# Layer 1's packed weights loaded and split in nine parts at the experts instead of twelve at the shared tiles, and two experts' weights loaded behind a tile's rows

### What does this kernel compute?

```python
def _expert(x, w1, b1, w3, b3, w2, b2):
    h = jax.nn.silu((x @ w1 + b1) * (x @ w3 + b3))
    return h @ w2 + b2
scores = jax.nn.softmax(xf @ gate_w.T, axis=-1)
_, idx = lax.top_k(scores + gate_b, 2)
w = jnp.take_along_axis(scores, idx, axis=-1)
rw = jnp.zeros((T, E)).at[jnp.arange(T)[:, None], idx].add(w)
h = jax.nn.silu((jnp.einsum('td,edh->teh', xf, w1) + b1) * (jnp.einsum('td,edh->teh', xf, w3) + b3))
y = jnp.einsum('te,ted->td', rw, jnp.einsum('teh,ehd->ted', h, w2) + b2)
out = y + _expert(xf, sw1, sb1, sw3, sb3, sw2, sb2)      # the shared expert
```

### Which lines change?

- The pack has nine parts (128 x 912 values, 456 KB) and no longer twelve (128 x 684, 342 KB). Part 0 is loaded at shared tile 7, part `e` at the start of routed expert `e`, ahead of its biases. Part `e - 1` is split after the first tile of expert `e`, the ninth in the first tile of the tail. The other shared tiles load and split nothing of the pack.
- `load_weights` is cut into `load_gate_up` (704 KB) and `load_down` (352 KB). For routed experts 1 and 2 the first was issued in tiles 1 and 5, with the rest right behind it, ahead of the tile's store. Now expert 1's biases and gate and up weights are issued in tile 2, its down weights in tile 3, expert 2's in tiles 5 and 6, each behind the store and the load of rows of that tile.

```diff
             def load_weights(e, u):
+                load_gate_up(e, u)
+                load_down(e, u)
+
+            def load_gate_up(e, u):
                 sp.dma_start(w13_32[:, u, :, :], ...)
+
+            def load_down(e, u):
                 sp.dma_start(w2_32[:, u, 0:2, :], ...)
                 sp.dma_start(w2_32[0:HT[2][1], u, 2, :], ...)
...
             def new_expert(e, u):        # SyncE
...
+                load_pack(e)
                 load_biases(e + 1, 1 - u)
                 sp.wait_ge(e_loaded.sem, e_loaded.at(e))
...
                 load_weights(e + 2, u)
...
-                load_pack(i)
                 load_turned(i + 3, i + 3 + (i + 3) // HEAD_TILES, i)
-                if is_int(i, 1):
-                    sp.wait_ge(b_loaded.sem, b_loaded.at(0))
-                    load_biases(1, 1)
-                    load_weights(1, 1)
-                if is_int(i, 5):
-                    sp.wait_ge(e_loaded.sem, e_loaded.at(0))
-                    load_weights(2, 0)
                 if before is not None:
                     store(i - 1, dram["y"], i - 1)
                     if i + 1 < HEAD_TILES - 1:
                         load_x1(i + 1, i + 1)
-                if is_int(i, HEAD_TILES - 1):
-                    load_pack(PACK_PARTS - 1)
+                if is_int(i, 2):
+                    sp.wait_ge(b_loaded.sem, b_loaded.at(0))
+                    load_biases(1, 1)
+                    load_gate_up(1, 1)
+                if is_int(i, 3):
+                    load_down(1, 1)
+                if is_int(i, 5):
+                    sp.wait_ge(e_loaded.sem, e_loaded.at(0))
+                    load_gate_up(2, 0)
+                if is_int(i, 6):
+                    load_down(2, 0)
+                if is_int(i, 7):
+                    load_pack(0)
...
             def tile(...):               # ScalarE; VectorE in the same way
-                if stage in (HEAD, TURN) and not is_int(i, 0):
-                    pack_part(i - 1)
-                elif stage in range(2):
-                    pack_part(HEAD_TILES - 1 + stage)
+                if is_int(stage, 0):
+                    pack_part(E)
...
             def after_first(e, u, first):
                 split_in(e + 1, 1 - u, 1, first)
+                if not is_int(e, 0):
+                    pack_part(e - 1)
...
-PACK_PARTS = HEAD_TILES + 1
+PACK_PARTS = E + 1
```

More of the change, by code:

```diff
@@ L1738, in tile @@
                     place(i)
[L1739 to L1743, removed]
+                if is_int(stage, 0):
+                    pack_part(E)
+                if stage == TAIL_TILES - 3:
                     first_sums(0)
```

### Where does the old version spend its time?

The page is one execution under the profiler, slowest core; times in us unless marked ns, Lnnn a source line. Parts: engine busy times, 40 slices in busy tenths (PEclk is TensorE's granted clock), DMA queues, the critical chain, the costliest instruction groups (busy, mean ns, idle before and its releaser), DMA issues. The chain is left out here.

```text
span 1238.2 us, 26768 instructions
## 1 busy us (share of the span) xinstructions
PE 1126.6 (91%) x8899; PEld 750.7 (61%) x8931; DVE 895.9 (72%) x2220; ACT 674.8 (55%) x1464; POOL 528.4 (43%) x743
## 2 busy tenths in 40 slices
PE   7799999999999888989999999879898898988998
PEld 3355555555555467879988888745364554635555
DVE  5878888887887867766666667658667585765866
ACT  2356556565565565656566666536445363553653
POOL 6443343333422259343444444225272543636324
PEclk9799999999999998999999999979998998999999
DMA  7457444535445136652324534422223121331212
GB/s 171 99 91 208 100 92 101 100 73 108 98 76 109 33 94 225 196 171 77 128 79 118 161 121 126 141 86 87 86 76 113 34 102 40 105 128 34 85 35 69
DMA packets 105044, 129.36 MB, mean 104 GB/s; under 512 B 14976, under 2 KB 92736, under 8 KB 103936
## 3 DMA queue, kind: packets, MB, share of 16 engines
q1 hardware_dynamic: 93712, 109.08, 33.0%
q0 software_dynamic: 6912, 18.88, 5.2%
q10 hardware_dynamic: 4336, 0.34, 0.3%
HBM read 84.70 MB, written 43.38 MB: 103 GB/s over the span
## 5 line engine op out<-in xcount | busy, mean ns | idle before, releaser
L594 ACT ACTIVATE p<-bank 128x384 f32<-128x384 f32 (+1 forms) x384 | 191.7, 531 | 183.4 <-PE bank L1070 135.6
L826 DVE TENSOR_REDUCE neg_max<-bank 128x1 f16<-128x384 f32 (+3 forms) x352 | 219.8, 641 | 64.5 <-PE bank L1058 55.5
L511 POOL TENSOR_SCALAR_AFFINE_SELECT p<-p 128x256 f32<-128x256 f32 x256 | 104.5, 412 | 232.2 <-ACT p L594 231.6
L1055 PE MATMUL bank<-k_stack,q_stack 96*128 96x384 f16 (+3 forms) x512 | 133.0, 312 | 22.9 <-DVE neg_max L826 13.6
L2121 POOL TENSOR_TENSOR up_lo<-up_sq,up_hi 128x512 f16<-128x512 f32 x32 | 43.9, 1398 | 159.5 <-ACT up_hi L2178 159.5
L181 PE MATMUL bank<-xT,pack_hi 128*128 128x512 f16 x208 | 85.1, 409 | 28.2 <-ACT l_sc L2182 24.3
L1531 POOL DMA_INDIRECT fetched<-xn_dram,token_now x80 | 80.8, 1010 | 42.9 <-POOL token_now L1527 29.9
L2132 POOL TENSOR_TENSOR he_lo<-he_sq,he_hi 128x512 f16<-128x512 f32 x64 | 79.8, 1269 | 36.7 <-ACT he_hi L2221 36.6
L1070 PE MATMUL bank<-q_stack,k_stack 97*128 97x512 f16 (+1 forms) x256 | 91.2, 359 | 3.7 <-ACT p L594 2.0
L1608 ACT ACTIVATE wqkv<-bank,b 128x256 f32<-128x256 f32 (+1 forms) x126 | 58.4, 468 | 53.2 <-PE bank L183 49.4
L1697 DVE TENSOR_TENSOR h_lo<-h,h_hi 128x256 f16<-128x256 f32 x159 | 68.0, 430 | 26.1 <-ACT h_hi L1617 19.9
(11 more groups left out here) (348 smaller groups left out, 3383.8 us busy)
## 6 DMA issues: line engine op xcount, KB each, us to landing
w_bc<-wT_dram SPq DMA_DIRECT2D x8, 2048.0 KB, 8.3
y_routed_dram<-y SPq DMA_DIRECT2D x37, 256.0 KB
w<-in_w SPq DMA_DIRECT2D x10, 704.0 KB
pack<-in_pack SPq DMA_DIRECT2D x12, 342.0 KB
xr<-in_x SPq DMA_DIRECT2D x8, 512.0 KB, 6.6
xn_dram<-xn SPq DMA_DIRECT2D x8, 512.0 KB, 3.0
qk_hi_dram<-qk_hi SPq DMA_DIRECT2D x16, 256.0 KB, 2.7
qk_lo_dram<-qk_lo SPq DMA_DIRECT2D x16, 256.0 KB, 2.8
```

The lines of the kernel that those rows point to most:

```text
L511: pool.affine_select(out=diagonal, in_=diagonal, pattern=[[0, 2], [1, P]], compare_op=ALU.is_ge, fill=0.0, base=0, channel_multiplier=-1). ...
L594: act.activation(p32[:, s // GH % 2, s % GH, cols], s_bank[n][:, 0:cols.stop - cols.start], ACT.Exp).then_inc(p_exp.sem, 1)
L826: dve.tensor_reduce(neg_max[:, g % 2, 0:GH * TT].rearrange("p (h t) -> p h t", t=TT)[:, heads[0]:heads[-1] + 1, j], a_bank[c % 2][:, 0:len ...
L1055: pe.matmul(to[:, at * w:(at + 1) * w], q_stack[0:STK, u, h0 + h, j * P:(j + 1) * P], k_stack[0:STK, u, h0 + h, 0:w], start=at == 0, stop= ...
```

### How fast was the old version?

| | before |
|---|---|
| median of 3 runs | 1240.23 us (1239.04 to 1243.93) |
| profiled execution: its time, its span | 1239.93 us, 1238.2 us |
| PE, DVE, ACT, POOL busy | 91%, 72%, 55%, 43% of the span |
| PE busy 482 to 506 us (shared tiles) | 24.0 of 24.0 us |
| PE busy 560 to 640 us (experts) | 80.0 of 80.0 us, granted clock 1.00 |
| first and last store of a shared tile before the experts | 466.2, 536.4 us |
| stores of routed tiles | 545.9 to 786.8 us, 37 of them |

### What was expected?

TensorE was taken to bound the kernel at shared tiles and experts, except where a store of y lies behind loads in the queue. Terms: 7.5 + 0.5 - 0.8 - 1.4 = 5.8 us less, forecast 1234.4 us, range 1229.5 to 1241.

### What happened to the run time?

The kernel needs nearly the same time, 0.47% more.

| | before | after |
|---|---|---|
| median | 1240.29 us (1236.76 to 1247.17, 39 runs) | 1247.12 us (1240.12 to 1251.05, 39 runs) |
| ratio, 95% interval | | 1.0047 (1.0036 to 1.0057) |
| profiled execution: its span | 1238.2 us | 1243.0 us |
| PE busy | 1126.6 us | 1129.1 us |

The kernel became slower: by 0.47%, about 5.8 us, by the ratio on record, and by 6.8 us between the two medians, where 5.8 us less had been forecast. The two traces, cut at the times at which SyncE issued its loads and stores, show where. (Shared tiles: first load of the stage to the first biases that are loaded when expert 1 begins. Experts: from there to the first store of a tail tile. Tail: from there to the first load of layer 1's bias. Layer 1: from there to the end.)

A forecast was written before the change was run, and what follows sets the result against it.

The forecast's parts named there:

- the cost of the loads at the experts: At the eight experts: 0.8 us added at expert 1 and 0.2 us at each of seven others, 1.4 us.
- the stop behind expert 1's weights: Shared tiles: 4.9 us standstill and 2.6 us of slow clock go with the weights behind the store, 7.5 us less.
- relieved engines: Shared tiles: without splits ScalarE saves 0.76 us and VectorE 0.86 us a tile; TensorE sets the pace, 0.5 us at most.
- VectorE's wait for the store has slack: At the experts other than expert 1: slack, and splits falling between products, leave 0.2 us for each of seven.
- The price of one transfer: Pack part ahead of an expert's first store: 467 thousand bytes take 1.6 us at 296 GB/s.
- the discount: At the experts: of 1.6 us, 0.8 us counted at expert 1, 0.2 us at each of seven others.
- strongest way to the other side: Eight experts: first store 1.6 us later, second tile 0.5 us, 17 us against 8 won: 1249 us; slower at 0.07.

### Why was the prediction wrong?

The kernel was forecast 5.8 us faster and came out slower, by 5.8 us by the ratio and 6.8 us by the medians. The gain was there; the cost of the loads at the experts was put far too low; and the tail, which no term covered, took 3.8 us more in the traces.

**The gain at the shared tiles was right in size.** It was put at 7.5 us for the stop behind expert 1's weights (4.9 us of standing still and 2.6 us of slow clock) and 0.5 us for relieved engines; the stage became 9.0 us shorter. The cost of the slow clock of the earlier trace rows shows in the count of matmuls: 18 in 3.67 busy us at 0.50 and 31 in 4.00 us at 0.80. At the 39 in 4.00 us that the kernel before made at 1.00 from 482 to 486 us, these 49 would take 5.0 us and not 7.7, which is 2.6 us less, an estimate from these counts. The reason given for the gain was half of the truth: with the weights moved alone the stage was 6.6 us shorter, with the pack moved alone 8.4 us. Each takes enough bytes out of the queue ahead of the store, so the two gains are one gain, had once.

**The term that failed is the cost of the pack's loads at the experts.** The prediction put 0.8 us at expert 1 and 0.2 us at each of the seven others, 2.2 us in all, because "VectorE's wait for the store has slack". (Part of the 2.2 us was for the splits.) The eight experts took 257.3 us after and 248.8 us before, 8.5 us more. At the starts of the first seven experts VectorE's waits for the store of y were 5.0, 2.0, 2.5, 1.6, 3.2, 1.4 and 2.1 us before, and 6.9, 2.9, 4.4, 3.2, 4.7, 1.8 and 2.8 us after: 8.9 us more, 1.3 us each. At the eighth it fell, from 1.4 to 0.3 us. TensorE's own waits for y grew by 6.0 us: the slack took a third and not, as the prediction had it, nearly all. The price of one transfer, 467 thousand bytes at 296 GB/s or 1.6 us, was a good estimate; the discount was not. Two numbers of the kernel before could have told it. TensorE waited 2.8 us where VectorE waited 5.0, and 1.0 us where VectorE waited 3.2, so the slack was about 2.2 us, and all eight waits, the shortest 1.4 us, were within 0.8 us of it or past it. And SyncE pauses only 0.5 to 1.5 us between the biases and the weights, in which the biases' own 256 KB move too, so little of the part's 1.6 us was hidden there. The prediction had named nearly this outcome as its strongest way to the other side, with slower by over 0.5% at 0.07: every first store late by the full 1.6 us, which TensorE feels in full, and each second tile by 0.5 us for the splits, 1249 us. The stores came late by nearly that much; the 4 us for the splits did not show.

**The main cause of the slower kernel is that at each routed expert the part of the pack stands in the queue ahead of the expert's first store.** y has one buffer; the late store holds up VectorE's next y, and that holds up TensorE: 9.8 us of such waits at the experts, in five places, against 3.8 us in two. With that load moved behind the first store, and nothing else changed, the kernel ran at 0.9959 of the time before, where the whole change ran at 1.0047, 11 us apart; on the chip of that run, the kernel with the loads ahead of the store, and the weights of experts 1 and 2 in their old place, took 1243.19 us and this one 1233.8 us. With the loads at the shared tiles and the splits left at the experts it ran at 0.9955, and the experts took 249.9 us. With the same bytes loaded twice it ran at 1.0102, with 17.1 us of these waits. With the load behind the weights but still ahead of the store it ran at 1.0067. The splits, the rival cause, cost 1 to 2.5 us at the experts in the traces and nothing that the kernel's time shows: with all loads at the shared tiles it ran at 0.9955 with the splits at the experts, and at 0.9954 with the pack left as it was. How the 11 us divide is less sure than that they hang on the load's place: the trace with the load moved has 254.2 us at the experts, only some 3 us less, and 5.4 us of waits for y, 4.4 us less.

**The stop at expert 1 cost more than its length.** Around it, the kernel after shows (length, busy time of each engine, granted clock, DMA share, GB/s):

```profile
539.00:543.00 4.00, 2.82 (x26) 2.47 (x24) 0.00 (x0) 1.90 (x4) 1.38 (x3) 1.00 0.93 338
543.00:547.00 4.00, 0.48 (x3) 0.36 (x4) 1.30 (x4) 0.00 (x0) 1.33 (x2) 0.70 0.41 128
547.00:551.00 4.00, 4.00 (x21) 2.82 (x20) 2.08 (x5) 1.87 (x6) 0.00 (x0) 0.50 0.19 66
551.00:555.00 4.00, 4.00 (x36) 3.67 (x35) 2.05 (x5) 1.24 (x3) 0.61 (x1) 0.95 0.19 66
```

After 4.7 us of standing still TensorE made 21 matmuls in 4.00 us at a granted clock of 0.50; the same kernel made 39 in each 4.00 us at 1.00 from 466 to 482 us. The kernel before had this too: its stop of 2.8 us there was followed by a stretch of 4 us with 21 matmuls at 0.58, so little of the 8.5 us is new slow clock. The later stops of the kernel after, 0.6, 1.4, 2.5 and 0.6 us, left the clock at 1.00. That was not so in every trace. The experts as one stretch, in the kernel after and then in the kernel with the pack's part of the change alone:

```profile
533.00:791.00 258.00, 238.75 (x2141) 215.60 (x2140) 166.49 (x371) 160.38 (x407) 99.97 (x138) 0.99 0.44 130
533.00:799.00 266.00, 245.60 (x2141) 219.31 (x2139) 167.01 (x370) 160.43 (x406) 101.46 (x139) 0.96 0.45 126
```

The same code, with the same 2141 matmuls on record, took 6.9 us more of TensorE's time, at a lower clock. So the length of the experts in a single trace holds a share of slow clock that varies.

**A second path may have been overlooked.** The rows of the routed tokens are fetched through GpSimd's queue, and TensorE waited longer for them too once the part was there: its waits for the turned rows went from 2.8 to 4.1 us. That the part held up this fetch as well is the author's guess, and the waits fit it only in part. They were 2.6 to 2.8 us in the four kernels without such a load at the experts and 3.1 us with it behind the store; with it ahead of the store four kernels had 4.1 to 5.9 us, but a fifth had 1.9 us. No run here moved this fetch by itself, so this path, 1.3 us of the 8.5 us at most, is not shown.

**What is not settled.** In the pair of traces the tail took 3.8 us more, 35.0 us for 31.2. In the kernel after, TensorE issued one to three matmuls at a time, 0.5 to 1.4 us apart (columns as above):

```profile
796.00:798.00 2.00, 1.11 (x7) 0.35 (x5) 0.48 (x1) 0.47 (x1) 1.70 (x2) 1.00 0.43 125
798.00:800.00 2.00, 0.65 (x3) 0.31 (x4) 0.42 (x1) 0.72 (x2) 1.01 (x2) 1.00 0.27 78
800.00:802.00 2.00, 1.34 (x7) 1.02 (x7) 0.07 (x1) 0.82 (x3) 0.00 (x0) 0.64 0.22 66
802.00:804.00 2.00, 2.00 (x11) 1.87 (x10) 1.81 (x5) 1.23 (x4) 0.00 (x0) 0.51 0.01 4
```

The kernel before has a shorter such patch, and its clock stays at 1.00:

```profile
798.00:800.00 2.00, 0.71 (x5) 0.39 (x4) 1.93 (x6) 0.00 (x0) 1.70 (x2) 1.00 0.47 136
800.00:802.00 2.00, 1.08 (x9) 0.63 (x9) 1.70 (x5) 0.58 (x2) 0.17 (x1) 1.00 0.87 248
802.00:804.00 2.00, 2.00 (x21) 1.78 (x19) 1.75 (x5) 2.00 (x7) 0.00 (x0) 1.00 0.20 75
```

From 802 to 804 us one made 11 matmuls and the other 21, so part of the tail's 3.8 us, about 1 us by this count (an estimate from 39 matmuls in 4 us), is half clock after the patch. Seven of the eight kernels with the longer tail show this drop of the clock behind the patch, the two with the short tail do not; why the patch is longer in some is open.

All ten kernels have such a patch, in the second or third tile of the tail, while GpSimd gathers the first routed rows. The profile gives "issue" as the releaser, that is nothing it can show. The tail took 33.5 to 35.0 us in eight kernels and about 31 us in two, the kernel before and the one with only the weights moved. Moving the ninth split to the second tile of the tail left it at 34.4 us; putting both of the old tail's splits in the first tile made it 34.7 us. It decides less than it seems to: with the loads out of the experts, and a tail of 33.8 us, the kernel was as fast (0.9955) as with the weights moved alone and a tail of 30.8 us (0.9954). Layer 1, which nothing here changes, took 411.1 to 417.0 us in the ten traces. Part of that goes with the chip: 411.4 and 411.9 us on one whose kernel before took 1235.68 us, 411.1 to 415.6 us on one with 1236.58 us, 416.6 us twice on one with 1242.41 us. So one pair of traces does not place the last 4 us. For the same reason the 11 us between ratios are a surer measure of the load's price than the 8.5 us of the experts in one pair of traces.

### What carries over to other kernels?

Here a load whose result was not needed soon still had a price, since an engine waited for the store behind it to free its only buffer: the ratio was 1.0047 with the part ahead of each expert's first store and 0.9959 with it behind. Place such a load behind the last transfer that somebody waits for, and not at the start of a stage where biases, weights and the first store are issued together. Before calling a wait off the path, read its slack from the places where it already stops the next engine (here 5.0 us stopped TensorE for 2.8, and 3.2 us for 1.0), and add the transfer in full.

### What did the runs show that was not expected?

- Two remedies for the same stop did not add up: the shared tiles were 6.6 us shorter with the weights moved, 8.4 us with the pack moved and 9.0 us with both. Against a sum of 15.0 us, the second brought 0.6 to 2.4 us.
- Nine loads of 467 thousand bytes cost the shared tiles nothing when each was issued behind that tile's store (81.7 us with them, 81.3 us with one), while eight of them at the experts, ahead of the store, went with 7.4 us more there (257.3 against 249.9 us). The bytes are the same; their place in the queue makes the price.
- Layer 1 varied by 5.9 us (411.1 to 417.0 us) between traces of kernels whose code there is the same, in part with the chip that they ran on.
